# DLRM interaction and top MLP on one core: dense rows moved into spare partitions of the pair tiles, half-word ids, evictions written in runs

## Chip, core and metric

The kernel runs on one core of a Trainium2 chip. The metric is the device time of one execution in microseconds (us). The kernel before was timed in three runs; one further execution was profiled, and its trace is what all rows below come from.

## What is computed

512 samples; each has 26 ids, one for each of 26 embedding tables (seven of them have 1,000 rows, the others 1,250 to 125,000), and a dense vector `r_dense_x` of 128 numbers. All is float32.

```python
e = jnp.stack([tbl_0[ids[:, 0]], ..., tbl_25[ids[:, 25]]], axis=1)   # 512 x 26 x 128
combined = jnp.concatenate([e, r_dense_x[:, None, :]], axis=1)        # 512 x 27 x 128
interact = jnp.einsum('bfd,bgd->bfg', combined, combined)
z = interact[:, triu_i, triu_j]                                       # the 351 pairs f < g
h = jnp.concatenate([z, r_dense_x], axis=1)                           # 512 x 479
h = jnp.maximum(h @ W_top1 + b_top1, 0.0)                             # 512
h = jnp.maximum(h @ W_top2 + b_top2, 0.0)                             # 256
y = h @ W_top3
```

## The kernel before

**Tiles.** The batch is cut into four tiles of 128 samples. The kernel is raw: each engine walks one list of steps made by `plan()`, and semaphores hold the engines together. So the order on each engine is fixed by that list, and an engine that waits at a step holds up everything behind it.

**Seven small tables (prologue).** For each of the seven 1,000-row tables, SP loads its 512 ids, sent to 125 partitions (L295, tile `arrivals`, called `hot_ids_b` in the code, 250 KB of int32), and the table itself, 500 KB in two DMAs of 112 and 13 partitions (L304). A table's load may start when the table two before it has been split (`table_lo_done`). ACT copies the table to `table_hi` (L368), DVE subtracts to get `table_lo` (L469), DVE builds seven one-hot matrices by comparing ids with row numbers (L485), ACT the eighth (L380, L385), and PE multiplies tables by one-hots (L595, L597; bank `h_bank` or `ht_bank`, alternating). ACT moves the result, one slot of all 512 samples, into `combined_t` (L403).

**Nineteen big tables.** POOL issues one indirect DMA for each tile and table, 76 in all (L355), in the order of tiles and, in a tile, of six groups of 4, 4, 4, 4, 2 and 1 tables. Tile t+2's gathers reuse tile t's buffer. PE transposes a group into a slot bank (L610), ACT moves it to `combined_t` (L420). In `plan()`, `take` puts these transposes between the steps of the tile before.

**Pair products.** `combined_t` is laid out as [128 partitions (the dimension d), tile, k (32), j (4), slot (32)]. Sample j*32+k of a tile has its 27 vectors next to each other in the last axis. One PE product takes four samples (stationary 128 columns, moving 4 x 26 columns, L631), and gives their dot products on four diagonal blocks of 32 partitions. Step "dots" is a span of 8 such products into two PSUM banks; a tile has four spans, and there are two span buffers, so span m+2 waits until span m has been moved out. Each span is moved out by 16 small copies (`move_dots`): DVE takes two of the four samples' blocks (L284), ACT the other two (L431); each has 4 copies per block, one for each quarter q of the 26 columns (7, 7, 7 and 5 of them). They go to `pairs`, [128, 7 chunks, 128 samples], where quarter q lies in partitions 32q to 32q+26; the 5 partitions behind stay zero (one row is 1.0, for the bias).

**First layer.** Step "split" waits for both engines' moves; ACT copies `pairs` to `pairs_hi` in three parts (L439) and DVE subtracts to get `pairs_lo` (L507). The same is done with the weights (`w1_hi` L444, `w1_lo` L519) and with the dense input (`x_hi` L411, `x_lo` L493). "layer1" then runs 8 chunks (the dense one first, then the 7 of `pairs`), three products each (L571, L572, L575), into `h_bank`, in four parts with transposes between them. After it come ReLU (L450), "turn" (transposes L659, copy L526) and "layer2" (L678, L535, L537). The last tile's first layer is done in two halves of 256 columns (`last_layer1`), its tail is L455, L670, L543, L691, L549, L699, L555.

**The end of a tile.** For tile 3 the plan is: transposes of its last groups (4 and 5), "turn" of tile 2, the four spans of tile 3, layer 2 of tile 2, and then the halves of the last layer 1.

## Time and profile before

| | us |
|---|---|
| median of 3 runs | 138.16 (137.9 to 138.63) |
| the profiled execution | 137.04 |
| its span in the trace | 135.2 |

| engine | busy us | share of the span |
|---|---|---|
| PE (products) | 109.7 | 81% |
| ACT | 89.4 | 66% |
| POOL | 83.6 | 62% |
| DVE | 79.8 | 59% |

The span runs from the first to the last instruction in the trace; the 1.84 us between 135.2 and 137.04 lie outside it. "Busy" leaves out the issuing of DMAs, and with POOL also the 0.30 us between one gather and the next. The granted clock of PE is given as a share of full speed (1.00 is 2.4 GHz, 0.50 is 1.2 GHz), and the DMA share is the mean over the core's 16 DMA engines. In a list of instructions in order of time, the bracket at a row's end is how long the engine had been idle before it and who ended the idle time. A wait for several semaphores is put down to the one that came last by the profile, also where that engine had long been done.

### The profile page before, as it was taken

The numbers are of one execution on the slowest core, as the hardware profiler recorded it, in microseconds if no ns is written. First come the engines' busy times: TensorE is split into PE (matmuls) and PEld (weight loads), VectorE is DVE, ScalarE is ACT, GpSimd is POOL, SyncE is SP. The second block draws the span as 40 slices with busy tenths as digits, with TensorE's granted clock in tenths as the row PEclk, the third lists the DMA queues.
The fourth block names the chain that finished last, engine by engine and source line by source line (L and its number), as shares of the span: only waits on it lengthen the run. The fifth ranks groups of instructions, "written<-read, shape, count | busy, mean of one in ns | idle before, by whom it ended". The sixth has DMA issues, their size and how long they took to land.

```text
span 135.2 us, 1985 instructions
## 1 busy us (share of the span) xinstructions
PE 109.7 (81%) x641; PEld 92.4 (68%) x641; DVE 79.8 (59%) x227; ACT 89.4 (66%) x210; POOL 83.6 (62%) x83
## 2 busy tenths in 40 slices
PE   5908973969859498966299999879999999898992
PEld 5807751846738387955278989668997778787980
DVE  6066293897674895679830699600896603987222
ACT  4070336689786999999744699864899763997110
POOL 3787878888778889787878777777877810000000
PEclk9985699999999999999959999999999999999999
DMA  3797675667799247921212111211221200000000
GB/s 63 202 248 182 187 220 152 159 190 193 153 252 295 75 133 231 273 82 40 58 39 58 57 40 58 62 40 58 58 56 44 61 24 0 0 5 0 0 0 1
DMA packets 6694, 13.69 MB, mean 101 GB/s; under 512 B 1794, under 2 KB 2566, under 8 KB 6684
## 3 DMA queue, kind: packets, MB, share of 16 engines
q1 hardware_dynamic: 4252, 8.58, 23.3%
q0 software_dynamic: 2432, 4.99, 13.1%
q8 instruction: 5, 0.08, 0.3%
q14 instruction: 5, 0.04, 0.1%
HBM read 13.56 MB, written 0.00 MB: 100 GB/s over the span
## 4 chain that ended last, share of the span: by engine, by line
PE 48%; ACT 19%; DMA 14%; issue 9%; DVE 6%; SPq 2%; ACTq 0%
PE dot_span L631 15%; DMA arrivals<-tbl 14%; ACT pairs L431 10%; PE h_bank L571 5%; PE h_bank L575 5%; PE h_bank L572 5%; PE slot_bank L610 4%; DVE pairs L284 4%; ACT combined_t L420 4%; PE ht_bank L595 3%; PE ht_bank L597 3%; PE h_bank L595 2%; PE h_bank L597 2%; ACT one_hot L385 1%; DVE one_hot L485 1%
## 5 line engine op out<-in xcount | busy, mean ns | idle before, releaser
L355 POOL DMA_INDIRECT gathered<-tbl,idx x76 | 82.9, 1090 | 24.1 <-issue 22.2
L284 DVE COPY pairs<-dot_span 27x56 f32<-27x56 f32 (+1 forms) x128 | 31.0, 242 | 17.9 <-PE dot_span L631 16.0
L431 ACT ACTIVATE pairs<-dot_span 27x56 f32<-27x56 f32 (+1 forms) x128 | 32.7, 256 | 6.5 <-PE dot_span L631 4.8
L631 PE MATMUL dot_span<-combined_t 128*128 128x104 f32 x256 | 31.4, 276 | 3.0 <-DVE pairs L284 1.3
L631 PEld LDWEIGHTS dot_span<-combined_t 128*128 128x128 f32 x256 | 29.8, 192 | 5.0 <-DVE pairs L284 3.9
L420 ACT ACTIVATE combined_t<-slot_bank 128x512 f32<-128x512 f32 (+2 forms) x24 | 20.5, 899 | 5.4 <-PE slot_bank L610 5.3
L485 DVE TENSOR_SCALAR one_hot<-arrivals,row_numbers 125x512 fp32r<-125x512 int32 x49 | 20.1, 480 | 3.6 <-DMA arrivals<-hot_ids 3.6
L595 PE MATMUL h_bank<-one_hot,table_hi 125*128 125x512 f32 x32 | 14.8, 461 | 6.5 <-DVE table_lo L469 3.9
L469 DVE TENSOR_TENSOR table_lo<-arrivals,table_hi 125x1024 fp32r<-125x1024 f32 (+1 forms) x8 | 8.7, 1092 | 13.2 <-ACT table_hi L368 10.7
L571 PE MATMUL h_bank<-w_hi,pairs_hi 128*128 128x512 f32 (+1 forms) x28 | 11.5, 410 | 5.1 <-issue 3.7
L595 PE MATMUL ht_bank<-one_hot,table_hi 125*128 125x512 f32 x24 | 10.0, 415 | 5.6 <-ACT one_hot L385 4.8
L368 ACT ACTIVATE table_hi<-arrivals 125x1024 fp32r<-125x1024 f32 (+1 forms) x8 | 7.5, 953 | 10.4 <-DMA arrivals<-tbl 7.0
L597 PE MATMUL h_bank<-one_hot,table_lo 125*128 125x512 f32 x32 | 13.9, 436 | 0.0
L595 PEld LDWEIGHTS h_bank<-one_hot,table_hi 125*128 125x128 f32 x32 | 7.0, 218 | 9.1 <-DVE table_lo L469 4.1
L610 PE MATMUL slot_bank<-ident,gathered 128*128 128x128 f32 x76 | 11.7, 278 | 0.9 <-ACT combined_t L420 0.9
L610 PEld LDWEIGHTS slot_bank<-ident,gathered 128*128 128x128 f32 x76 | 9.6, 145 | 3.1 <-ACT combined_t L420 1.1
L575 PE MATMUL h_bank<-w_hi,pairs_lo 128*128 128x512 f32 (+1 forms) x28 | 11.1, 398 | 0.0
L572 PE MATMUL h_bank<-w_lo,pairs_hi 128*128 128x512 f32 (+1 forms) x28 | 10.7, 381 | 0.0
L571 PEld LDWEIGHTS h_bank<-w_hi,pairs_hi 128*128 128x128 f32 x28 | 5.6, 201 | 7.1 <-issue 5.8
L595 PEld LDWEIGHTS ht_bank<-one_hot,table_hi 125*128 125x128 f32 x24 | 4.5, 187 | 8.0 <-ACT one_hot L385 6.0
L597 PE MATMUL ht_bank<-one_hot,table_lo 125*128 125x512 f32 x24 | 9.4, 391 | 0.0
L380 ACT ACTIVATE distance<-arrivals,last_rows 125x512 f32<-125x512 int32 x7 | 4.9, 695 | 4.9 <-DMA arrivals<-hot_ids 4.9
(73 smaller groups left out, 119.9 us busy)
## 6 DMA issues: line engine op xcount, KB each, us to landing
arrivals<-tbl SPq DMA_DIRECT2D x7, 448.0 KB
arrivals<-w_pairs SPq DMA_DIRECT2D x7, 256.0 KB, 3.9
arrivals<-hot_ids SPq DMA_DIRECT2D x7, 250.0 KB
gathered<-tbl,idx POOLq DMA_INDIRECT x76, 2.8
w_sb<-w SPq DMA_DIRECT2D x1, 512.0 KB, 5.4
arrivals<-tbl SPq DMA_DIRECT2D x7, 52.0 KB
x_t<-dense_t SPq DMA_DIRECT2D x1, 256.0 KB, 11.9
arrivals<-w_dense SPq DMA_DIRECT2D x1, 256.0 KB, 8.8
```

Source lines behind the costliest of these rows:

```text
L284: last = copy(dst, src)
L355: pool.indirect_dma_start(gathered[:, t % GATHER_RING, n, :], None, tables[GATHERED[n]], bass.IndirectOffsetOnAxis(ap=idx[:, at:at + 1], a ...
L420: act.activation(combined_t[:, i, :, :, lo:hi].rearrange("p k j g -> p g j k"), slot_banks[n % 2][:, 0:g * P].rearrange("p (g j k) -> p g ...
L431: move_dots(lambda d, a: act.activation(d, a, ACT.Copy), i, m, (2, 3)).then_inc(moved_act, 1)
L485: dve.tensor_scalar(one_hot[:, n % HOT_RING, :], hot_ids_b[:, i % IDB_RING, :], row_numbers[CHUNKS[i]][:, c:c + 1], None, ALU.is_equal).th ...
L571: pe.matmul(to, hi, w1_hi[:, c, lo_col:hi_col], start=(n == 0), stop=False)
L572: pe.matmul(to, hi, w1_lo[:, c, lo_col:hi_col], start=False, stop=False)
L575: last = pe.matmul(to, lo, w1_hi[:, c, lo_col:hi_col], start=False, stop=(n == len(parts) - 1))
L595: pe.matmul(bank[:], table_hi[:, r, c * D:(c + 1) * D], one_hot[:, m % HOT_RING, :], start=(c == 0), stop=False)
L597: last = pe.matmul(bank[:], table_lo[:, r, c * D:(c + 1) * D], one_hot[:, m % HOT_RING, :], start=False, stop=(c == CHUNKS[i] - 1))
L610: last = pe.transpose(bank[:, m * P:(m + 1) * P], gathered[:, i % GATHER_RING, lo + m, :], ident[:])
L631: last = pe.matmul(dot_spans[n % 2][:, at:at + QUADS * COLS], combined_t[:, i, k].rearrange("p j s -> p (j s)"), combined_t[:, i, k, :, 1: ...
```

## The change

- **Dense rows in the pair tiles.** The last quarter of the pair columns now starts at column 19 instead of 21 (`first_col`), so all four quarters have 7 columns, and a copy moves 26 partitions instead of 27. Six partitions of each quarter of `pairs` are free in every tile. The host lays the 128 rows of the transposed dense input, and a row of ones for the bias, into an array `x_rows` in that arrangement, and four DMAs load it (each 6 partitions of 14 KB). The dense chunk of the first layer, `x_hi`, `x_lo`, their steps and the two memsets of `pairs` go. Layer 1 has 7 chunks of 3 products.
- **`pairs` for every tile.** `pairs` has four buffers, so the waits of "dots" for `pairs_lo_done` and for the memsets go. ACT's first "split" waits for `x_rows`.
- **Half-word ids.** The small tables' ids come as int16 (125 KB a table instead of 250 KB), in a tensor of their own.
- **Evictions in runs.** The copies of L284 and L431 run through the 8 samples innermost (8 neighbouring elements are written, and read at a distance of 104 elements in PSUM); before, they ran through the 7 columns innermost (read next to each other, written 128 elements apart). L420 runs through the tables of a group innermost (4, 2 or 1 neighbouring elements written, read 128 apart); before, it read in order and wrote 128 apart. L403 and L414 run through j instead of k innermost (written 32 apart, read 32 apart; before, written 128 apart and read in order).
- **Loads.** Weight chunks 0, 1 and 2 are loaded right behind the last table without a wait, then `x_rows`, then chunks 3 and 4 when table 5 has been split, 5 and 6 when table 6 has.
- **Descriptor memory.** `dynamic_dma_scratch_size` is 8192; before, it was left at its default, 16384.

```diff
-L1_PARTS = [(0, 1), (1, 4), (4, 6), (6, W_CHUNKS)]
+L1_PARTS = [(0, 1), (1, 3), (3, 5), (5, QCOLS)]
...
-def quad_cols(q):
-    return min(QCOLS, COLS - q * QCOLS)
+def first_col(q):
+    return min(q * QCOLS, COLS - QCOLS)
...
-        pairs = sb("pairs", [P, QCOLS, P])
+        pairs = sb("pairs", [P, TILES, QCOLS, P])
...
+        hot_ids_b = sb("hot_ids_b", [ROW_PARTS, IDB_RING, B], i16)
...
         def hot_slot(i):
-            return combined_t[:, :, :, :, i].rearrange("p t k j -> p t j k")
+            return combined_t[:, :, :, :, i]
         def by_batch(ap):
-            return ap.rearrange("p (t j k) -> p t j k", t=TILES, j=QUADS)
+            return ap.rearrange("p (t j k) -> p t k j", t=TILES, j=QUADS)
...
-                    at = q * QCOLS + j * COLS
-                    src = span[j * QUAD:j * QUAD + SLOTS, :, 0:BANK_GROUPS * QUADS * COLS].rearrange(
-                        "p b (k c) -> p b k c", k=BANK_GROUPS)[:, :, :, at:at + n]
+                    at = first_col(q) + j * COLS
+                    src = span[j * QUAD:j * QUAD + COLS, :, 0:BANK_GROUPS * QUADS * COLS].rearrange(
+                        "p b (k c) -> p b k c", k=BANK_GROUPS)[:, :, :, at:at + QCOLS].rearrange("p b k c -> p c b k")
                     k = j * QUAD + m * SPAN_ROWS
-                    dst = pairs[q * QUAD:q * QUAD + SLOTS, 0:n, k:k + SPAN_ROWS].rearrange(
-                        "p c (b k) -> p b k c", b=SPAN_BANKS)
+                    dst = pairs[q * QUAD:q * QUAD + COLS, t, :, k:k + SPAN_ROWS].rearrange(
+                        "p c (b k) -> p c b k", b=SPAN_BANKS)
...
+            load_weights([0, 1, 2])
+            for q in range(QUADS):
+                sp.dma_start(pairs[(q + 1) * QUAD - SPARE:(q + 1) * QUAD], x_rows[q]).then_inc(x_rows_in, 16)
             sp.wait_ge(table_lo_done, tables_split(N_HOT - 1))
-            load_weights([0, 1])
...
+            load_weights([3, 4])
+            sp.wait_ge(table_lo_done, tables_split(N_HOT))
+            load_weights([5, 6])
...
-                    act.activation(combined_t[:, i, :, :, lo:hi].rearrange("p k j g -> p g j k"),
-                                   slot_banks[n % 2][:, 0:g * P].rearrange("p (g j k) -> p g j k", g=g, j=QUADS),
+                    act.activation(combined_t[:, i, :, :, lo:hi],
+                                   slot_banks[n % 2][:, 0:g * P].rearrange("p (g j k) -> p k j g", g=g, j=QUADS),
...
-                    if m == 0 and i == 0:
-                        act.wait_ge(pads_done, 3)
-                    elif m == 0:
-                        act.wait_ge(pairs_lo_done, PARTS * i)
...
-        "hot_ids": np.ascontiguousarray(a["ids"].T[ONE_HOT]),
+        "hot_ids": np.ascontiguousarray(np.ascontiguousarray(a["ids"].T[ONE_HOT]).view(np.int16)[:, ::2]),
...
-    nc = bacc.Bacc("TRN2", target_bir_lowering=False, num_devices=1)
+    nc = bacc.Bacc("TRN2", target_bir_lowering=False, num_devices=1, dynamic_dma_scratch_size=8192)
```

**PE, tile 2, behind the second group of tile 3's transposes.** Before (`x_hi` and `x_lo` are the dense chunk; the brackets are the semaphores it waits for):

```order
L610 MATMUL slot_bank1<-ident,gathered 128x128 [waits rows_in1_1,slots_filled]
L610 MATMUL slot_bank1<-ident,gathered 128x128 x3
L571 MATMUL h_bank<-w1_hi,x_hi 128x512 [waits h1_done]
L572 MATMUL h_bank<-w1_lo,x_hi 128x512
L575 MATMUL h_bank<-w1_hi,x_lo 128x512
L571 MATMUL h_bank<-w1_hi,pairs_hi 128x512 [waits pairs_hi_done,h1_done]
L572 MATMUL h_bank<-w1_lo,pairs_hi 128x512
L575 MATMUL h_bank<-w1_hi,pairs_lo 128x512 [waits pairs_lo_done]
```

and now:

```order
L591 MATMUL slot_bank1<-ident,gathered 128x128 [waits rows_in1_1,slots_filled]
L591 MATMUL slot_bank1<-ident,gathered 128x128 x3
L552 MATMUL h_bank<-w1_hi,pairs_hi 128x512 [waits pairs_hi_done,h1_done]
L553 MATMUL h_bank<-w1_lo,pairs_hi 128x512
L556 MATMUL h_bank<-w1_hi,pairs_lo 128x512 [waits pairs_lo_done]
```

The three dense products, which had nothing to wait for in `pairs_hi`, are gone; between the groups of transposes stand the same products of `pairs` as before.

**SP, the loads behind table 6.** Before:

```order
L304 DMA arrivals<-tbl 13x1024
L316 DMA arrivals<-w_dense 128x512
L316 DMA arrivals<-w_pairs 128x512 [waits table_lo_done]
L316 DMA arrivals<-w_pairs 128x512
L316 DMA arrivals<-w_pairs 128x512 [waits last_hot_built,hot_built] x2
L316 DMA arrivals<-w_pairs 128x512 [waits last_hot_built,hot_built,table_lo_done]
```

and now:

```order
L307 DMA arrivals<-tbl 13x1024
L318 DMA arrivals<-w_pairs 128x512 x3
L322 DMA pairs<-x_rows 6x3584 x4
L318 DMA arrivals<-w_pairs 128x512 [waits table_lo_done]
L318 DMA arrivals<-w_pairs 128x512
L318 DMA arrivals<-w_pairs 128x512 [waits table_lo_done]
L318 DMA arrivals<-w_pairs 128x512
```

Three weight chunks and the four loads of `x_rows` now stand behind the last table with no wait of SP before them.

## Rows read from the trace of the kernel before

**Rows 1.** The page's chain that ended last: shares of the span by engine.

```profile
PE 48%; ACT 19%; DMA 14%; issue 9%; DVE 6%; SPq 2%; ACTq 0%
```

**Rows 2.** Stretches of the prologue: busy us (count) of each engine, PE clock, DMA share, GB/s.

```profile
36.00:37.00 1.00, 1.00 (x6) 0.84 (x5) 0.04 (x1) 0.21 (x2) 0.94 (x1) 1.00 0.32 111
37.00:39.00 2.00, 1.55 (x7) 0.94 (x5) 0.92 (x1) 2.00 (x3) 1.39 (x3) 1.00 0.97 277
```

**Rows 3.** ACT in order of time: the split of table 2.

```profile
21.34 1.06 ACT L368 ACTIVATE table_hi<-arrivals 125x1024 fp32r<-125x1024 f32 x1 [3.18 <-PE ht_bank L597]
```

**Rows 4.** POOL in order of time: the first gather, two long ones, the last.

```profile
2.82 1.10 POOL L355 DMA_INDIRECT gathered<-tbl,idx  x1 [1.25 <-DMA idx<-ids]
...
44.60 2.09 POOL L355 DMA_INDIRECT gathered<-tbl,idx  x1 [0.30 <-issue]
...
49.84 3.56 POOL L355 DMA_INDIRECT gathered<-tbl,idx  x1 [0.30 <-issue]
...
107.60 0.94 POOL L355 DMA_INDIRECT gathered<-tbl,idx  x1 [0.30 <-issue]
```

**Rows 5.** DVE in order of time, beside those two long gathers.

```profile
44.56 1.23 DVE L469 TENSOR_TENSOR table_lo<-arrivals,table_hi 125x1024 fp32r<-125x1024 f32 x1 [2.48 <-PE ht_bank L597]
...
49.56 0.62 DVE L493 TENSOR_TENSOR x_lo<-x_t,x_hi 128x512 fp32r<-128x512 f32 x1
50.11 2.47 DVE L519 TENSOR_TENSOR w_lo<-arrivals,w_hi 128x512 fp32r<-128x512 f32 x4
```

**Rows 6.** The gathers' line, 107 to 109 us: from issue to landing.

```profile
DMA to landing us min/median/max: 2.5/3.1/3.7
```

**Rows 7.** PE in order of time: tile 3's last transposes, then its four spans.

```profile
110.89 0.49 PE L610 MATMUL slot_bank<-ident,gathered 128*128 128x128 f32 x3
...
112.46 3.82 PE L631 MATMUL dot_span<-combined_t 128*128 128x104 f32 x32
116.84 4.13 PE L631 MATMUL dot_span<-combined_t 128*128 128x104 f32 x32 [0.57 <-ACT pairs L431]
```

**Rows 8.** ACT in order of time, tile 3: its 32 moves, then the split.

```profile
114.53 8.65 ACT L431 ACTIVATE pairs<-dot_span 27x56 f32<-27x56 f32 x32 [2.12 <-PE dot_span L631]
123.21 1.14 ACT L439 ACTIVATE pairs_hi<-pairs 128x128 fp32r<-128x128 f32 x3
```

**Rows 9.** Groups by line and shape: count, busy us, mean ns, idle before.

```profile
L431 ACT ACTIVATE pairs<-dot_span 27x56 f32<-27x56 f32 x96 | 25.3, 264 | 6.1 <-PE dot_span L631 4.8
L284 DVE COPY pairs<-dot_span 27x56 f32<-27x56 f32 x96 | 23.9, 249 | 17.5 <-PE dot_span L631 16.0
L420 ACT ACTIVATE combined_t<-slot_bank 128x512 f32<-128x512 f32 x16 | 17.1, 1081 | 3.6 <-PE slot_bank L610 3.4
...
L284 DVE COPY pairs<-dot_span 27x40 f32<-27x40 f32 x32 | 7.1, 222 | 0.4
...
L526 DVE COPY h_t<-ht_bank 128x512 f32<-128x512 f32 x3 | 2.1, 691 | 5.1 <-PE ht_bank L659 5.0
...
L450 ACT ACTIVATE h<-h_bank 128x512 f32<-128x512 f32 x3 | 1.8, 597 | 3.3 <-PE h_bank L575 3.3
```

**Rows 10.** PE in order of time, second half of the last layer 1.

```profile
126.43 0.28 PE L571 MATMUL slot_bank<-w_hi,x_hi 128*128 128x256 f32 x1
126.79 0.28 PE L571 MATMUL slot_bank<-w_hi,pairs_hi 128*128 128x256 f32 x1
```

**Rows 11.** PE in order of time: products that ended a long idle time.

```profile
10.51 0.79 PE L595 MATMUL h_bank<-one_hot,table_hi 125*128 125x512 f32 x1 [3.85 <-DVE table_lo L469]
...
23.78 0.50 PE L595 MATMUL ht_bank<-one_hot,table_hi 125*128 125x512 f32 x1 [2.44 <-ACT one_hot L385]
...
66.78 0.48 PE L571 MATMUL h_bank<-w_hi,pairs_hi 128*128 128x512 f32 x1 [3.68 <-issue]
```

**Rows 12.** Two stretches in the columns of Rows 2.

```profile
9.50:16.00 6.50, 5.49 (x13) 4.33 (x14) 2.48 (x5) 1.80 (x3) 4.94 (x5) 0.50 0.75 191
67.50:70.50 3.00, 3.00 (x9) 2.22 (x9) 1.39 (x2) 1.53 (x3) 2.39 (x3) 0.50 0.15 44
```

117 lines of the change are left out of this document (51 added, 66 removed).

## The prediction, made before the changed kernel was run

> **What bounds the kernel now.** I read the chain that ended last first. It gives PE 48% of the span, ACT 19% and DMA 14% [rows 1], so no single engine is the answer and the kernel has to be read stage by stage. In the prologue (the first third) the DMA share goes up and down in waves: stretches at 0.31 to 0.32 of the 16 engines (five of them) with 111 GB/s, and then stretches near 1 with 277 GB/s [rows 2]. 0.31 is 5/16, and I read it as the ids' loads, whose 125 partitions divide by five and by nothing else up to 16; a table's load stands behind its ids on the same queue. ACT waits for these loads: 3.18 us at the split of table 2 [rows 3]. The row puts it down to PE, but PE had finished with the buffer (table 0's) long before; of that step's two conditions only the load is left.
>
> Second, and more important, POOL. Its 76 gathers run one after another from 2.82 to 108.5 us, each 0.94 us and 0.30 us of issue, with no wait for anybody that is worth naming [rows 4]. The last one starts at 107.60, lands 2.5 us later, at 110.1 [rows 6], and PE transposes its rows at the end of the piece that starts at 110.89 [rows 7]: 0.9 us of slack in 135. Undisturbed, 76 x 1.245 = 94.6 us would end at 97.4; the other 11.1 us are long gathers. The long ones stand beside DVE's subtractions, which read two SBUF operands: 2.09 us beside L469, 3.56 us beside L493 and four of L519 [rows 4, 5].
>
> Third, the tail. Tile 3's four spans start at 112.46. Two span buffers make PE wait for the moves (0.57 us before the third span), the moves end at 123.2 [rows 7, 8], then come the two halves of the last layer 1, the second from 126.43 to 129.3 (8 chunks of 0.36) [rows 10], and 6 us of chain to the end.
>
> **The change, part by part.** The sum is made against the profiled execution, 137.04 us (span 135.2 and 1.84 around it), and then moved to the median, which stands 1.12 above it.
>
> *Half-word ids.* A table's 250 KB at 111 GB/s are 2.2 us; halved, 1.1 us less if the rate holds, nothing if it is the number of packets that costs. Three id loads lie ahead of table 2, so 3.3 us by the upper bound, against the 3.18 us that ACT waits. I take 3 us of prologue, bounds 0 and 5 (later tables' waits may go too). The one-hots and the ACT distance read int16 instead of int32, same element counts; no row of int16 is there, taken as equal.
>
> *Evictions.* Before, each element was written 512 bytes from the last one. By shape [rows 9]: ACT moves 128x512 in 1081 ns that way (L420), and 128x512 next to each other, also out of PSUM, in 597 ns (L450); DVE does 128x512 in order in 691 ns (L526). So ACT pays 484 / 512 = 0.95 ns per element for the scatter. DVE's two scattered shapes, 249 ns for 56 elements and 222 for 40, give 27 / 16 = 1.69 ns an element and a fixed 154; in order it is (691 - 154) / 512 = 1.05. Now the runs are written in order, 8 or 4 long, but PSUM is read 416 or 512 bytes apart, of which no row exists. Bounds: as fast as in order, 264 - 56 x 0.95 = 211 ns on ACT and 154 + 56 x 1.05 = 213 on DVE; or the cost follows the stride to the read side, and the 264 and 249 ns stay. I take the first: the write of a whole run is what the scattered form lacked, and the two engines, whose clocks differ, pay nearly the same for 56 scattered elements (264 and 249), which looks like the shared memory that they write to. The fourth copy of each block grows from 40 to 56 elements, which is in these figures already. L403 and L414 are scattered before and after; taken as equal.
>
> The Trainium skill speaks against this step: "SBUF — State Buffer", Door 1: The DMA port swizzle, has 16-byte lines in SBUF but 8-byte lines in PSUM, and says that non-contiguous patterns in PSUM slow matmuls. Read for ACT and DVE too, the strided read would be the dear side; it is the rival that ends slower, below. No row here reads PSUM with a stride.
>
> *Dense rows.* Twelve products of 128x512 fewer in tiles 0 to 2: they ran while PE waited for the split anyway, worth nothing. In the last tile, half 0's three also ran ahead of the split, worth nothing; half 1's three lie on the path: 126.43 to 126.79, 0.36 us [rows 10]. `x_hi`, `x_lo` and two memsets go; `x_lo` (0.62 us) is part of the block that held POOL up [rows 5], so 0.6 us of that goes. The rest of them lay beside waits of their engines.
>
> *x_rows and the weights.* 344 KB on few partitions and three earlier weight chunks stand behind table 6. The first split, which stands before the product at 66.78 [rows 11], needs `x_rows`: at 111 GB/s, the rate of the few-engine stretches [rows 2], they take 3.1 us, and even the first weights are split only at 50.1 [rows 5], 16 us before that. The weights' order in which they are needed is kept. Hidden; if a chunk were late, ACT would stand at `weights_hi` with the last small table's eviction queued behind it, at most by those 3.1 us, which POOL's stage would then hide.
>
> *Smaller descriptor memory.* No row prices it. At most POOL would have to wait once for an older gather to land, 2.5 us [rows 6]; POOL waits for no landing now, so 0.
>
> *What comes late next.* Everything up to here makes PE and ACT some 3 us earlier at tile 0 and more after it (each span's 8 moves 0.4 us less, each full L420 0.5 us less). POOL is not made earlier by any of it, except by fewer stalls. With 0.9 us of slack, the middle of the program becomes POOL's: PE will stand at the transposes of tile 3's groups. So the gain of prologue and middle is what POOL lets through:
> - POOL's last gather: 107.60 less 0.6 (x_lo), and a little for two subtractions that hit gathers badly; I take 0.8, range -2.5 to +1 because it is a matter of phase. It lands at 106.8 + 2.5 = 109.3. One transpose 0.27 (rows 7 has three in 0.49, overlapped), ACT's 128x128 copy about 0.3 (211 ns for 56 elements), hand-overs 0.2: the spans start at 110.1 instead of 112.46: -2.4.
> - The spans: before, 2.05 + 4 x 2.15 + waits = 10.75 us, bound by moves. With moves of 1.8 us a span PE is the bound: 4 x 2.05 + 1.85 = 10.05: -0.7. Layer 2 of tile 2 then ends before the last moves do, hidden as now.
> - Half 1: -0.36.
>
> Sum: 137.04 - 2.4 - 0.7 - 0.36 = 133.6, and with 1.12 for the median **134.7 us**.
>
> **Rivals.**
> 1. *The moves cost the same.* For it: the open side above. Then -0.7 becomes +0.2 (the 56-element fourth copies), 135.6. It leaves POOL in charge.
> 2. *PE's clock falls while it waits for POOL.* In this trace the clock went to 0.50 around idle times of 3.85 and 3.68 us, and not after one of 2.44 [rows 11], and stayed there for stretches of 3 and of 6.5 us [rows 12]. Between two groups of four gathers POOL takes 5.0 us, and PE has as little as 6 products of 512 columns (0.24 each, twice the 0.12 of rows 10) and 4 transposes (0.5), 1.9 us: 3.1 us idle. If the clock is low when the last spans start, they pay half of such a stretch, 1.5 to 3.3 us: 136.2 to 138.0, about 137.3. Against: 3.1 lies under both falls.
> 3. *Strided PSUM reads are dear (slower).* The moves of 16 spans, 8 in a row on each engine, are 128 copies on the path of ACT and DVE. If each takes 0.027 us more than the 0.264 now, they eat the 3 us of prologue and 0.36 of tail, and ACT, not POOL, ends last. It decides from 0.29 us a copy on. At 0.31 us it is 128 x 0.046 - 3.4 = +2.5, 140.7; at 0.35 us 145.8. I put it at 141.
> 4. *The ids do not get faster* (packets, not bytes). Then PE gains from the evictions alone, some 1.5 us a tile, still enough to use up POOL's slack: about 135. With rival 1 as well, the gain is the tail and a little: 137.2.
> 5. *POOL's stalls shrink by more than I took*, since DVE's subtractions shift against the gathers: down to 132.6.
>
> **Chances.** Forecast 0.50; moves the same 0.13; clock 0.18; dear reads 0.07; ids no faster 0.06; fewer stalls 0.06. The range leaves out the dear reads and part of the clock's upper end: 132.8 to 138.0. A change under 0.5% (0.7 us) can't be told from none, so "same" is 137.5 to 138.9. Faster: forecast, moves the same, ids, fewer stalls, and 0.07 of the clock case, 0.82. Same: 0.09, all clock. Slower: dear reads and the clock's and the descriptor memory's worst, 0.09.
>
> **What the profile after would show.** Right: stretches at DMA share 0.31 about half as long, table 2's split near 18 us; L422 (was L431) near 211 ns and L415 (was L420) near 600 ns for four tables; PE idle at L591 for several us in tiles 1 to 3, the longest before tile 3's later groups; POOL's last gather at 105 to 108.6 and still the last to be waited for; 10.05 us from the first span's product to the last split. Wrong: POOL's last gather far from 106.8, or PE reaching tile 3's last group after it has landed; copies over 0.3 us; a clock of 0.50 in the last spans.

## The result and the profile after

The kernel after took 131.44 us in the median against 138.31 of the kernel before on the same chip: ratio 0.9495, 95% interval 0.9453 to 0.9536. The forecast of 134.7 was right in its sign and 3.3 us too high, and 131.44 lies below its range. The profiled execution took 131.49 us, with a span of 129.7 (before 137.04 and 135.2). Single executions of one kernel lie up to several per cent apart: medians below take all of them, ratios and their intervals only those within 1.5% of the fastest.

The page's chain that ended last, by engine, as in [rows 1]:

```profile
POOL 60%; issue 18%; PE 12%; DMA 3%; DVE 3%; POOLq 1%; ACT 1%
```

PE led this chain with 48% before. Now it runs back through POOL's gathers almost to the program's start (POOL and "issue", mostly the 0.30 us between two gathers, are 78%). This is the forecast's main claim, but a chain names only the path that ended last, and not how close the next one was: the experiments below show it to be close.

POOL and PE in order of time at the end of the gathers, to hold beside [rows 4, 7] (start, us, what, and in brackets the idle time before it):

```profile
104.97 0.94 POOL L353 DMA_INDIRECT gathered<-tbl,idx  x1 [0.30 <-issue]
...
103.85 0.63 PE L591 MATMUL slot_bank<-ident,gathered 128*128 128x128 f32 x4 [1.53 <-DMA gathered<-tbl,idx]
107.03 0.41 PE L591 MATMUL slot_bank<-ident,gathered 128*128 128x128 f32 x2 [1.17 <-DMA gathered<-tbl,idx]
107.59 0.30 PE L591 MATMUL slot_bank<-ident,gathered 128*128 128x128 f32 x1 [0.16 <-DMA gathered<-tbl,idx]
108.37 3.82 PE L612 MATMUL dot_span<-combined_t 128*128 128x104 f32 x32
112.34 3.79 PE L612 MATMUL dot_span<-combined_t 128*128 128x104 f32 x32 [0.15 <-DVE pairs L287]
```

PE waits for tile 3's last three groups, 2.9 us together (in tiles 1 and 2 it waits for a gather once, 0.97 us), and tile 3's spans start 3.40 us behind the start of POOL's last gather. Before, the two stood 4.86 us apart.

The copies by line and shape, as in [rows 9]:

```profile
L422 ACT ACTIVATE pairs<-dot_span 26x56 f32<-26x56 f32 x128 | 26.8, 209 | 8.5 <-PE dot_span L612 7.0
L287 DVE COPY pairs<-dot_span 26x56 f32<-26x56 f32 x128 | 26.5, 207 | 20.1 <-PE dot_span L612 18.4
L415 ACT ACTIVATE combined_t<-slot_bank 128x512 f32<-128x512 f32 x16 | 9.4, 594 | 7.3 <-PE slot_bank L591 7.2
L415 ACT ACTIVATE combined_t<-slot_bank 128x128 f32<-128x128 f32 x4 | 1.6, 394 | 0.2
```

209 and 207 ns (forecast 211 and 213), and 594 ns (forecast about 600): as fast as copies in order, although PSUM is read with a stride. L415 with one table only (394 ns, before 431) has runs of one element and gained little. The forecast named the Trainium skill's rule that non-contiguous patterns in PSUM slow matmuls ("SBUF — State Buffer", Door 1: The DMA port swizzle), read for ACT and DVE as a rival. Here it is not so for their reads.

### The profile page after: what moved, and what is told of

Same layout as the page of the kernel before. It is cut to its first block, busy times and chain, and to the rows that moved or that the text cites. A ratio compares the mean times of both kernels' runs of the same rounds, so it can differ in the third digit from the quotient of the medians.

```text
span 129.7 us, 1943 instructions
## 1 busy us (share of the span) xinstructions
PE 107.3 (83%) x626; PEld 90.5 (70%) x626; DVE 73.5 (57%) x223; ACT 75.4 (58%) x208; POOL 80.9 (62%) x83
## 3 DMA queue, kind: packets, MB, share of 16 engines
q1 hardware_dynamic: 4156, 7.76, 23.4%
## 4 chain that ended last, share of the span: by engine, by line
POOL 60%; issue 18%; PE 12%; DMA 3%; DVE 3%; POOLq 1%; ACT 1%
POOL gathered L353 60%; PE dot_span L612 5%; DVE pairs L287 2%; DMA gathered<-tbl,idx 2%; DMA idx<-ids 1%; PE ht_bank L670 1%; POOLq L157 1%; PE h_bank L552 1%; PE h_bank L556 1%; PE slot_bank L556 1%; PE slot_bank L552 1%; PE slot_bank L553 1%; PE h_bank L553 1%; ACT pairs L422 0%; PE ht_bank L665 0%
## 5 line engine op out<-in xcount | busy, mean ns | idle before, releaser
L353 POOL DMA_INDIRECT gathered<-tbl,idx x76 | 80.1, 1055 | 24.2 <-issue 22.9
L287 DVE COPY pairs<-dot_span 26x56 f32<-26x56 f32 x128 | 26.5, 207 | 20.1 <-PE dot_span L612 18.4
L612 PE MATMUL dot_span<-combined_t 128*128 128x104 f32 x256 | 30.7, 275 | 2.3 <-DVE pairs L287 1.2
L422 ACT ACTIVATE pairs<-dot_span 26x56 f32<-26x56 f32 x128 | 26.8, 209 | 8.5 <-PE dot_span L612 7.0
L478 DVE TENSOR_SCALAR one_hot<-hot_ids_b,row_numbers 125x512 fp32r<-125x512 int16 x49 | 20.3, 485 | 2.2 <-DMA hot_ids_b<-hot_ids 2.2
L415 ACT ACTIVATE combined_t<-slot_bank 128x512 f32<-128x512 f32 (+2 forms) x24 | 12.3, 530 | 11.1 <-PE slot_bank L591 10.7
L576 PE MATMUL h_bank<-one_hot,table_hi 125*128 125x512 f32 x32 | 15.4, 483 | 3.3 <-DVE table_lo L462 2.6
L591 PE MATMUL slot_bank<-ident,gathered 128*128 128x128 f32 x76 | 12.2, 280 | 4.3 <-DMA gathered<-tbl,idx 3.8
L552 PE MATMUL h_bank<-w_hi,pairs_hi 128*128 128x512 f32 (+1 forms) x28 | 11.7, 416 | 4.4 <-ACT pairs_hi L432 4.4
L578 PE MATMUL h_bank<-one_hot,table_lo 125*128 125x512 f32 x32 | 14.4, 451 | 0.0
L556 PE MATMUL h_bank<-w_hi,pairs_lo 128*128 128x512 f32 (+1 forms) x28 | 10.9, 391 | 0.0
L553 PE MATMUL h_bank<-w_lo,pairs_hi 128*128 128x512 f32 (+1 forms) x28 | 10.7, 381 | 0.0
L578 PEld LDWEIGHTS h_bank<-one_hot,table_lo 125*128 125x128 f32 x32 | 7.4, 232 | 1.5
## 6 DMA issues: line engine op xcount, KB each, us to landing
arrivals<-w_pairs SPq DMA_DIRECT2D x7, 256.0 KB, 11.7
w_sb<-w SPq DMA_DIRECT2D x1, 512.0 KB, 12.4
```

What stands on the lines that cost most here:

```text
L287: last = copy(dst, src)
L353: pool.indirect_dma_start(gathered[:, t % GATHER_RING, n, :], None, tables[GATHERED[n]], bass.IndirectOffsetOnAxis(ap=idx[:, at:at + 1], a ...
L415: act.activation(combined_t[:, i, :, :, lo:hi], slot_banks[n % 2][:, 0:g * P].rearrange("p (g j k) -> p k j g", g=g, j=QUADS), ACT.Copy).t ...
L422: move_dots(lambda d, a: act.activation(d, a, ACT.Copy), i, m, (2, 3)).then_inc(moved_act, 1)
L478: dve.tensor_scalar(one_hot[:, n % HOT_RING, :], hot_ids_b[:, i % IDB_RING, :], row_numbers[CHUNKS[i]][:, c:c + 1], None, ALU.is_equal).th ...
L552: pe.matmul(to, hi, w1_hi[:, c, lo_col:hi_col], start=(c == 0), stop=False)
```

## Experiments

In most kernels three numbers tell the story: when tile 0's spans start, when POOL's last gather starts, and when tile 3's spans start. All are from the profiled execution.

| kernel | median, us | tile 0's spans | last gather | tile 3's spans | span |
|---|---|---|---|---|---|
| before | 138.31 | 52.24 | 107.60 | 112.46 | 135.2 |
| after | 131.44 | 50.65 | 104.97 | 108.37 | 129.7 |
| after, measured again | 131.27 | 50.80 | 104.42 | 107.92 | 129.2 |
| all copies scattered | 138.88 | 51.97 | 106.07 | 115.05 | 137.6 |
| moves scattered | 136.06 | 50.88 | 103.30 | 112.47 | 135.0 |
| ids int32 | 135.79 | 55.97 | 103.45 | 112.91 | 134.2 |
| after, four gathers fewer | 131.17 | 50.87 | 99.11 | 108.28 | 129.6 |
| before, copies in runs | 132.45 | 50.90 | 106.64 | 110.06 | 131.7 |
| the same with int16 ids | 134.30 | 46.07 | 106.66 | 110.39 | 132.0 |
| x_rows behind all weights (e3) | 133.55 | 54.44 | 103.98 | 110.93 | 132.2 |
| x_rows later still (e5) | 132.74 | 47.92 | 106.93 | 111.53 | 132.8 |
| x_rows later, weights too (e6) | 134.29 | 45.67 | 104.75 | 108.88 | 130.2 |
| x_rows by tile | 131.81 | 49.31 | 106.12 | 109.72 | 132.6 |
| the same, four gathers fewer | 125.86 | 48.44 | 101.64 | 105.38 | 126.7 |
| x_rows by tile, six subtractions more | 131.51 | 47.38 | 103.13 | 106.66 | 128.0 |
| after, halved subtractions | 130.34 | 50.16 | 102.50 | 106.74 | 128.0 |
| x_rows by tile, halved subtractions | 130.21 | 45.55 | 103.38 | 107.09 | 128.4 |

Not all rows come from one chip. The kernel before, measured beside them, took 136.49 to 138.31 us, so a difference between two rows of under some 1.5 us shows nothing unless the text says that the two stood side by side.

Where POOL is late, the fifth column is the fourth plus 3.4 to 3.7. Where it is more, PE and ACT are late. PE's own pace shows where it waits for no gather: with the copies in runs tile 3's spans then start 17.8 us behind tile 2's (90.47 and 108.28 in e4_no_gathers, 88.92 and 106.74 in v1_half_subtractions). From 87.58 in the kernel after that gives 105.4, so POOL cost 3.0 us there; from 89.55 in its second profile it gives 107.4 against 107.92, so POOL cost 0.6. The span is the fifth plus 21.3 wherever the copies write in runs, the dense chunk is gone and the clock is full, plus 21.6 with the dense chunk, and plus 22.5 to 22.7 with scattered copies.

### The copies

```diff
-                                   slot_banks[n % 2][:, 0:g * P].rearrange("p (g j k) -> p k j g", g=g, j=QUADS),
+                                   slot_banks[n % 2][:, 0:g * P].rearrange("p (g j k) -> p g j k", g=g, j=QUADS),
```

This is one of the lines of e1_scattered; the others go back in the same way. In e1m_moves_scattered only `move_dots` goes back.

> The kernel after, but all copies that move results into combined_t and pairs run in the order of the kernel before (each element is written 128 or 512 bytes from the last). Shapes and counts stay. Theory A (POOL's gathers set the start of tile 3's spans, 108.4 us in the trace, and PE and ACT come only some 3 us behind it: PE's waits for gathers in tile 3 are 1.53 + 1.17 + 0.16 us): copies back at 264/249 ns and 1081 ns take up to 4 us per tile from ACT, more than the 3 us in hand, so ACT is the bound again; last gather's start stays near 105, spans start near 111 and last 10.8 instead of 9.6: 135.0. Theory B (the gain of the middle is POOL's alone): spans start at 108.4 as now, only they get longer: 132.7. Theory C (the copies are no faster for the order of loops, the gain came from elsewhere): 131.4.

> The kernel after with only the moves from the span banks into pairs (ACT's and DVE's 16 each per tile and span) in the order of before; the slot banks' copies stay in runs. All copies scattered cost 7.5 us (138.88 to 131.4), of which 1.25 lie behind the start of tile 3's spans. Theory I (ACT's time per tile decides: 32 moves x 0.055 = 1.8 us of moves, 4 x 0.49 + 0.23 = 2.2 us of slot copies, both lose in the same way until POOL's bound covers them): moves alone cost 1.25 behind the spans' start and 1 to 2 in front of it: 133 to 134.5. Theory J (moves carry it all): 137 and more.

PE in order of time, e1_scattered, the first spans of tiles 1, 2 and 3, then POOL's last gather:

```profile
75.77 1.93 PE L612 MATMUL dot_span<-combined_t 128*128 128x104 f32 x16
...
95.36 1.93 PE L612 MATMUL dot_span<-combined_t 128*128 128x104 f32 x16
...
115.05 3.82 PE L612 MATMUL dot_span<-combined_t 128*128 128x104 f32 x32
...
106.07 0.94 POOL L353 DMA_INDIRECT gathered<-tbl,idx  x1 [0.30 <-issue]
```

From tile 1's first span to tile 2's it is 19.6 us, and 19.7 to tile 3's. In the kernel after the first step is 17.4:

```profile
70.15 1.93 PE L612 MATMUL dot_span<-combined_t 128*128 128x104 f32 x16
...
87.58 1.93 PE L612 MATMUL dot_span<-combined_t 128*128 128x104 f32 x16
```

POOL needs 19 x 1.245 = 23.7 us for a tile. PE starts its spans some 50 us in and catches up with POOL tile by tile, and the two meet at tile 3. With scattered copies PE never gets there: tile 3's spans start 9 us behind the last gather. So the scattered order costs about 138.88 - 131.44 = 7.4 us. Theory A was right that POOL is not the bound then, and too cheap by 4 us. That ACT is the bound fits (its moves at 262 ns and its slot copies at 1083 are what got longer) but was not tested alone. With the moves alone scattered the step is 18.7 and the time 136.06: moves some 4.6 of the 7.4, theory I's mechanism with a larger price. That is the condition of my first rival, which had 0.9 us for it.

The same part alone, added to the kernel before:

> The kernel before with one part of the change alone: copies into combined_t and pairs in runs (read with a stride in PSUM). Moves 264/249 to 210 ns, 1081 to 595 ns. Theory A (POOL's last gather at 107.6 bounds the middle, tile 3's spans can start near 110.5 instead of 112.46 and last 9.7 to 10 us instead of 10.75): 138 - 2 - 1 = 135. Theory F (the middle was set by ACT and PE, and the copies carry the whole gain of the change, as the kernel with scattered copies stood at 138.9): 131.5 to 132.

132.45 against 136.83 beside it, ratio 0.970 (0.960 to 0.980): 4.4 us. Its last gather started at 106.64, tile 3's spans at 110.06, 3.4 behind: POOL is already the bound. Theory A had it 3 us under before, theory F 6: it lies between them. In the same measurement the whole change took 131.27, so with the copies in runs the other parts add 1.2 us (single executions 131.57 to 133.47 and 131.05 to 131.46). Without them they add nothing: e1_scattered took 138.88 against 138.01 of before beside it (ratio 1.017, interval 1.009 to 1.025).

### Is POOL the bound?

In e4_no_gathers the four gathers of tile 3's first group are left out, and PE transposes tile 1's rows in their place:

```diff
                 for g, (lo, hi) in enumerate(GROUPS):
+                    if t == TILES - 1 and g == 0:
+                        continue
```

> The kernel after without the four gathers of tile 3's first group (that group's transposes take tile 1's rows again); PE's work stays the same. POOL ends 4 x 1.245 = 5.0 us earlier. Theory A (POOL sets the start of tile 3's spans, PE and ACT 2.9 us behind): 131.4 - 2.9 = 128.5, spans start near 105.5, no wait for gathers left. Theory B (POOL far ahead of PE and ACT in weight): 126.5. Theory C (POOL is no bound): 131.4.

131.17, no gain. POOL's last gather started at 99.11, but tile 3's spans at 108.28. PE in order of time around tile 0, and the stretch 48 to 52 us (the last three numbers are the clock, the DMA share and GB/s):

```profile
47.39 1.09 PE L593 MATMUL slot_bank<-ident,gathered 128*128 128x128 f32 x4 [4.12 <-DMA gathered<-tbl,idx]
49.99 1.09 PE L593 MATMUL slot_bank<-ident,gathered 128*128 128x128 f32 x4 [1.51 <-DMA gathered<-tbl,idx]
50.87 5.14 PE L614 MATMUL dot_span<-combined_t 128*128 128x104 f32 x32
...
48.00:52.00 4.00, 2.49 (x13) 2.12 (x12) 0.69 (x1) 2.61 (x4) 3.08 (x4) 0.50 0.47 149
```

PE waited 5.6 us for tile 1's first groups, the clock fell to 0.50 (1.2 GHz), and the first 32 products took 5.14 us, not 3.79 (kernel after, at full clock). So tile 2's spans started 2.9 us later than in the kernel after, at 90.47, and PE's own path, with nothing to wait for in tile 3, reached the last spans at 108.28; in the kernel after POOL let them start at 108.37. Theory A's 128.5 had counted on the prologue of the first profile. The kernel after, measured again, shows one like this one's and a wait of only 0.37 us in tile 3:

> The kernel after, unchanged, beside the others of this call. 131.4 as before if its prologue comes out as in its first trace (first span at 50.65 us, gathers' landing 9.4 us at most); 132 to 133 if, as in the experiments so far, the second group of tile 1 lands at 48 to 51 us.

```profile
104.66 0.63 PE L591 MATMUL slot_bank<-ident,gathered 128*128 128x128 f32 x4 [0.37 <-DMA gathered<-tbl,idx]
```

So POOL and PE arrive within 0.6 to 3 us of each other, and taking work off POOL alone shows nothing. The test had to be repeated with another prologue; that is the next section.

### The dense rows' load

The gathers that landed late were issued next to `x_rows`. In the kernel after, a gather issued between 26 and 30 us landed after 9.4 us (median of three), and table 6 was split 9.2 us after its load was issued (before 8.5), ACT in order of time:

```profile
36.99 1.06 ACT L366 ACTIVATE table_hi<-arrivals 125x1024 fp32r<-125x1024 f32 x1 [2.77 <-DMA arrivals<-tbl]
...
48.98 0.63 ACT L437 ACTIVATE w_hi<-arrivals 128x512 fp32r<-128x512 f32 x1 [3.84 <-DMA arrivals<-w_pairs]
49.51 1.03 ACT L401 ACTIVATE combined_t<-h_bank 128x512 f32<-128x512 f32 x1
```

The second row is a weight chunk that landed 16 us after its issue (before, at most 6.7 for a chunk of `w_pairs`), and the third is the last small table's eviction, queued behind it; tile 0's spans follow at 50.65. In the second profile ACT waits 5.18 us at the same place. With `x_rows` loaded only behind that point (e5_x_late, nothing else changed) or not at all (c_ids), that eviction starts at 44.17. So the loads that I had called hidden gave back most of the prologue's gain: table 2 was split 5.8 us earlier than before, tile 0's spans started 1.6 us earlier.

> The kernel after, but SP waits for table 6 to land before it loads weight chunks 0 to 2, and x_rows are loaded last, behind chunk 6. Table 6 took 9.2 us from issue to landing with these loads behind it. Theory A: table 6 is split near 32 instead of 37, the first span starts near 47.5 instead of 50.65, and the end does not move since POOL sets it: 131.4, give or take 1 by which gathers stand beside DVE's subtractions. Theory B (PE and ACT set the end, POOL only seems to): 128.5 to 129.

> The kernel after, but SP issues the four x_rows loads only when PE has transposed tile 1's second group (the last one before tile 0's spans); they are needed 10 us later. Theory D (stretches with a DMA share of 1.0 and only 104 to 151 GB/s belong to x_rows, 344 KB into 24 partitions; they hold up table 6, the weights and the gathers, which landed after 7 to 12 us, and so the first span): table 6 lands at 33 to 35, landings of gathers stay under 6 us, first span at 45 to 47 us; then PE and ACT are 5 us and more ahead, and POOL's last gather near 105 alone sets the end: 131.4, within 1. Theory E (the weights' volume, not x_rows, holds up the rest): first span stays at 50 to 52, 131.5 to 132.5. Theory B (PE sets the end): 127.

> As the kernel with late x_rows, and SP also waits for table 6 to land before it loads weight chunks 0 to 2. Theory D: table 6 is no earlier by more than 1 us, first span within 1 us of the kernel with late x_rows: same time. Theory E: first span 3 us earlier than with late x_rows. By POOL's bound both give 131.4, within 1.

Medians 133.55, 132.74 and 134.29, single executions 129.91 to 134.26, 131.73 to 134.65 and 132.02 to 135.32: no gain. That they are worse than the kernel after (131.27 beside the last two) is not clear of this scatter. Tile 0's spans did start earlier in the last two, at 47.92 and 45.67 (late weights bring 2.2 us of that, theory E's part), but the gathers waited elsewhere, which none of the theories had. PE of e3_late_loads, the same kernel's stretch 44 to 48 us (us, busy us of PE, PEld, DVE, ACT, POOL, clock, DMA share, GB/s), and its gathers issued between 39 and 42 us:

```profile
53.56 1.09 PE L592 MATMUL slot_bank<-ident,gathered 128*128 128x128 f32 x4 [9.99 <-DMA gathered<-tbl,idx]
...
44.00:48.00 4.00, 0.00 (x0) 0.00 (x0) 0.14 (x1) 0.68 (x2) 3.09 (x4) 1.00 1.07 104
...
gathered<-tbl,idx POOLq DMA_INDIRECT x3, 11.9
```

In all three the slowest gathers beside `x_rows` land 10.5 to 12.4 us after their issue, and one group of tile 1 keeps PE waiting for 8 to 10 us. Is it `x_rows`, or the 512 KB of `w_sb` that follow them on the queue? `w_sb` lands 10.9 to 14.2 us after its issue in these three kernels, and 5.4 and 5.8 us after it in before and c_ids, which load it without `x_rows` ahead; before moved 286 to 317 GB/s then. So it is `x_rows`. The DMA share is 1.07 at 104 GB/s, against 0.97 and 277 GB/s in [rows 2]. The 344 KB go into 24 partitions, six next to each other in each quarter. The Trainium skill ("SBUF — State Buffer", Door 1: The DMA port swizzle) says that partitions reach memory through 16 ports chosen by bits 4 to 2 and bit 6 of the partition number, 27.2 GB/s each; by its table these 24 partitions reach four ports, 109 GB/s. The trace's 104 GB/s (96 in e5_x_late from 52 to 56 us, at a share of 1.17) agree, though gathers and other loads are in them. No run here varied the partitions, so the mechanism is argued and only the effect is shown. It would be another price than "at most 3.1 us, hidden": not the load's own time counts, but the gathers that land behind it.

e9_x_by_tile loads a quarter of them for each tile:

```diff
+            def load_x_rows(t):
+                for q in range(QUADS):
+                    sp.dma_start(pairs[(q + 1) * QUAD - SPARE:(q + 1) * QUAD, t], x_rows[q][:, t]
+                                 ).then_inc(x_rows_in[t], 16)
```

> The kernel after, but x_rows are loaded tile by tile, 86 KB each: tile 0's behind weight chunk 6, those of tiles 1 to 3 when PE has transposed the second group of that tile. Theory D (the 344 KB of x_rows go into 24 partitions at some 110 GB/s and hold up everything behind them; with them in one piece, a gather's landing was 8 to 12 us wherever they stood, and PE waited 3.6 to 9.1 us for one group): a quarter of that holds up 0.8 us; landings stay under 6 us, no wait of PE for a gather over 1.5 us in the prologue, first span at 46 to 48. PE and ACT then have 4 us or more in hand and POOL's last gather (start 104 to 105.5) sets the end: 130.5 to 131.4, 131.0. Theory B (POOL is no bound): 127.

> The kernel with x_rows loaded by tile, and without the four gathers of tile 3's first group (its transposes take tile 1's rows again), PE's work unchanged. POOL ends 5.0 us earlier. If the kernel with x_rows by tile is set by POOL, this one is 3 to 5 us faster than that one, 126 to 128. If it is set by PE and ACT (77 us from the first span on, as in the kernels whose PE never waited), no change.

The gathers beside tile 0's quarter landed within 6 us, but PE still waited 3.39 us before tile 0's spans, for a gather issued at 43.03 (in the kernel after 41.00), and the spans started at 49.31, not at 46 to 48. That was this one execution: five other profiles with `x_rows` by tile (six subtractions, t1 to t3 and v2, all below) have them at 45.55 to 48.67. The median is 131.81: nothing gained. Without the four gathers it is 125.86, 5.95 us less, where the kernel after had gained nothing. This shows POOL as the bound of this kernel. Between the two profiles (134.43 and 128.50 us, both 2.6 above their medians) the last gather moves by 106.12 - 101.64 = 4.5 us, tile 3's spans by 4.3, and the 1.6 us that are left are the clock. What makes the medians' difference 1 us more than the gathers' 5.0 was not looked into. PE of e9_x_by_tile in order of time and its clock (the third number from the end in the last two rows):

```profile
105.00 0.63 PE L597 MATMUL slot_bank<-ident,gathered 128*128 128x128 f32 x4 [1.55 <-DMA gathered<-tbl,idx]
108.56 0.57 PE L597 MATMUL slot_bank<-ident,gathered 128*128 128x128 f32 x3 [1.54 <-DMA gathered<-tbl,idx]
109.72 9.39 PE L618 MATMUL dot_span<-combined_t 128*128 128x104 f32 x64
...
110.00:112.00 2.00, 2.00 (x12) 2.00 (x12) 0.32 (x1) 0.00 (x0) 0.00 (x0) 0.51 0.00 0
112.00:114.00 2.00, 2.00 (x14) 2.00 (x13) 0.73 (x4) 0.74 (x4) 0.00 (x0) 0.63 0.00 0
```

64 products took 9.39 us here against 7.76 in the kernel after. This is my second rival, seen in a kernel where PE waits a little more: PE idle for POOL, the clock at half in the last spans, 1.6 us. It did not happen in the profiled execution of the kernel after, whose waits were 1.53 and 1.17. Nor does the length of a wait alone decide it: one of 2.70 us at that place (e11_six_subtractions) left the spans at full clock, 3.82 us for 32 products, and 2.82 and 0.69 us (t1_long_subtractions) did not, 5.22 us.

### The ids

In e2_ids32 the tile and the host's array are int32 again; c_ids is the kernel before with copies in runs and int16 ids.

> The kernel after, with the small tables' ids as int32 (250 KB a table, not 125). Theory A: the prologue gets 3 us later at table 2's split (15.5 to near 18.5) and ACT and PE reach tile 0 up to 3 us later, which is just what PE waits for gathers in tile 3 (2.9 us): 131.4 to 132.5, 132.0. Theory B (half-word ids carried most of the gain): 134 or more. Theory C (packets, not bytes, set an id load's time): table 2's split stays at 15.5 and the time at 131.4.

> The kernel before with two parts of the change, copies in runs and half-word ids; the dense chunk, its loads and the weights' order are the old ones. Beside it the kernel before with copies in runs alone was 4.4 us faster than before (132.45 to 136.83). Theory G (the ids bring 3 us to the prologue, but POOL's last gather at 105 to 106.6 sets the end): 131.5 to 132.5, PE waits 3 us longer for tile 3's gathers. Theory H (the ids are worth their 3 us also at the end, as the kernel after with int32 ids lost 4.4 us): 129.5.

With int32 ids the kernel after takes 135.79, 4.4 us more, the number of theory B: table 2 is split at 20.33 instead of 15.51, table 6 at 42.89 instead of 36.99, and tile 0's spans start at 55.97. POOL ends first (103.45) and PE's path decides. In c_ids, without `x_rows`, half-word ids brought tile 0's spans forward by 4.8 us (46.07 against 50.90) and nothing at the end: 134.3, no better than the 132.45 of b_runs, since there POOL was the bound already. Both profiles have their last gather at 106.6 to 106.7 and tile 3's spans near 110.2, and the profiled executions took 133.78 and 133.47. Theory G is right on the mechanism. The 1.9 us between the medians, measured on different chips, is open.

### What makes a gather long

The forecast put the 11.1 us of long gathers down to DVE's subtractions and took 0.8 us off. Six more subtractions, where DVE is idle otherwise, in the kernel with x_rows by tile:

```diff
+                        for n in range(6):
+                            dve.tensor_tensor(one_hot[:, n, :], w1_raw[0:ROW_PARTS, 4, :],
+                                              w1_hi[0:ROW_PARTS, 0, :].bitcast(f32), ALU.subtract)
```

> The kernel with x_rows loaded by tile, and six subtractions of 125x512 more on DVE (two SBUF operands, result not used) in the 6 us in which DVE sits idle in front of tile 2's spans: 6 x 0.69 = 4.1 us. If subtractions with two SBUF operands hold POOL up, one gather beside them takes 4 to 5 us instead of 0.94, POOL's last gather starts 3.5 us later and the time rises by 3 to 3.6. If the long gathers have another cause: last gather and time unchanged.

131.51, last gather at 103.13: no delay. One gather took 1.09 us, the others 0.94 to 0.95. The theory that 4.1 us of subtractions hold one gather for all that time fell. Three other blocks of DVE work at the same place, profiled once each:

> The kernel with x_rows loaded by tile, and three subtractions of 125x1024 (1.23 us each, two SBUF operands, the shape of the small tables' subtraction) in DVE's idle time before tile 2's spans. In six of 125x512 there, three gathers took 1.09, 0.94 and 0.94 us. If a gather that begins during a subtraction waits for the end of that one instruction, these gathers take 1.2 to 2.1 us each, as beside the table subtractions in the prologue; if the prologue's long gathers come from its DMA traffic, they stay at 0.94 to 1.1.

> The kernel with x_rows loaded by tile, and eight comparisons of 125x512 int16 (the one-hot's operation, 0.41 us each, one SBUF operand) at the same place. In the prologue a gather beside them often takes 1.28 us. If the comparisons do it: 1.28 here too, for two or three gathers. If the prologue's DMA traffic does it: 0.94.

> The kernel with x_rows loaded by tile, and four subtractions of 128x512 in a row at the same place, each with its semaphore wait and signal as those of the weights. Before the change such a block of one and four stretched one gather to 3.56 us. If the form of the block does it (semaphores, 128 partitions): one gather of 2.5 to 3.5 us here, last gather 2 us later. If not: 0.94 to 1.5.

DVE's block in t1 and the two gathers beside it, then the longest gather of t2 and of t3:

```profile
79.22 3.49 DVE L530 TENSOR_TENSOR one_hot<-arrivals,w_hi 125x1024 fp32r<-125x1024 f32 x3
...
80.10 1.16 POOL L360 DMA_INDIRECT gathered<-tbl,idx  x1 [0.30 <-issue]
81.56 1.96 POOL L360 DMA_INDIRECT gathered<-tbl,idx  x1 [0.30 <-issue]
```

```profile
79.91 1.29 POOL L360 DMA_INDIRECT gathered<-tbl,idx  x1 [0.30 <-issue]
```

```profile
84.03 1.24 POOL L360 DMA_INDIRECT gathered<-tbl,idx  x1 [0.30 <-issue]
```

Three instructions in 3.49 us begin at about 79.22, 80.38 and 81.55. The gather at 81.56 begins with the third and is 1.02 us longer than one undisturbed; the one at 80.10 begins near the end of the first, is 0.22 us longer and gets in at the boundary. t2: 0.35 us, the rest of one comparison. t3: 0.3 us, the rest of one 128x512 subtraction. Three other gathers, begun within 0.03 us of the start of one of these instructions, took 0.94 to 0.97 us. So at this place a gather waits at most for the rest of the one DVE instruction during which it begins, and its price is a matter of phase, up to one instruction's length. It rests on one gather for each kind of instruction. The Trainium skill ("SBUF — State Buffer", Who interferes with whom) has subtractions with two SBUF inputs contend with GpSimd's reads alone and infers that they do not hold up descriptor generation. The 1.96 us beside t1's third subtraction speaks against that inference. What t3 did not reproduce is the weights' block before [rows 4, 5], where one gather stood through x_lo and all four w_lo, 3.56 us. In the kernel after, w_lo came in pieces, since w_hi waited for its loads, and the longest gather there took 2.06:

```profile
42.58 2.06 POOL L353 DMA_INDIRECT gathered<-tbl,idx  x1 [0.30 <-issue]
```

Why the prologue's blocks are waited for as a whole, and the same block 40 us later is not, stays open.

### Halved subtractions

If the length of one instruction is the price, shorter ones are cheaper. v1 is the kernel after with each table's subtraction in two halves of 125x512, v2 the one with x_rows by tile:

```diff
-                    dve.tensor_tensor(table_lo[:, i % TABLE_RING, lo:hi], table_raw[:, i % TABLE_RING, lo:hi],
...
+                    step = hi - lo if i == 0 else (hi - lo) // 2
+                    for at in range(lo, hi, step):
+                        part = dve.tensor_tensor(table_lo[:, i % TABLE_RING, at:at + step],
```

> The kernel after, with the subtraction of each small table (125x1024, 1.23 us) as two instructions of 125x512. In the quiet test a gather that began during a subtraction waited for the end of that instruction: 1.02 us beside 125x1024, 0.15 beside 125x512. In the kernel after, the gathers beside the seven table subtractions are 3.1 us longer together than undisturbed. If it is the one instruction that is waited for also in the prologue: POOL's last gather 1 to 2 us earlier (103 to 104), spans start 1 to 1.5 us earlier as far as PE has that in hand: 130.2. If in the prologue a gather waits for the whole run of DVE instructions, as it did beside the weights' block: no change, 131.4.

> The same with x_rows loaded by tile. PE has some 2 us more in hand. If POOL gets 1.5 us faster: 129.5 to 130, unless PE's wait for tile 3's gathers (2 to 3 us) takes the clock to 0.50 where the last spans begin, which cost one profiled run 1.6 us: then 131. If the halves do nothing: 131.1 to 131.8, as that kernel before.

130.34 (129.41 to 131.08) and 130.21 us (128.69 to 131.97). POOL's last gather and tile 3's spans in v1:

```profile
102.50 0.94 POOL L353 DMA_INDIRECT gathered<-tbl,idx  x1 [0.30 <-PE slot_bank L594]
...
106.74 3.82 PE L615 MATMUL dot_span<-combined_t 128*128 128x104 f32 x32
```

The last gather starts 1.9 to 2.5 us earlier than in the two profiles of the kernel after, and PE, whose path is not shorter, lets 1.2 to 1.6 us of it through; in v1 PE waits for no gather of tile 3. The two halves cost DVE 1.29 us instead of 1.23.

Whether the halves did this is not shown. With whole subtractions the last gather started at 103.1 to 106.9 us in thirteen profiles of kernels with the change (103.13 with six subtractions more, 103.30 with the moves scattered, 103.45 with int32 ids), and v2's 103.38 lies inside; v1's 102.50 lies 0.6 us below. Gathers beside the table subtractions were together 2.3 and 2.0 us longer than 0.94 each in v1 and v2, and 2.2 to 5.5 us in the thirteen: the low end, but not outside. The rest of v1's gain comes from gathers beside the weights' subtractions (0.7 us against 2.4 and 1.9), which it leaves as they were. Of the times, before took 136.65 beside v1 and v2; the ratios are 0.956 (0.951 to 0.962) and 0.950 (0.943 to 0.957), against 0.950 and 0.964 of the kernel after in its two measurements and 0.964 of the kernel with x_rows by tile. None of these stood side by side. The halves may bring a microsecond; the runs don't settle it.

## Why the prediction was wrong

By its own sum, in the profiled execution of the kernel after:

| term | forecast | measured | difference |
|---|---|---|---|
| last gather's start | 106.8 | 104.97 | -1.83 |
| from there to tile 3's spans | 3.3 | 3.40 | +0.10 |
| spans, first product to last split | 10.05 | 9.64 | -0.41 |
| from the last split to the end | 11.6 | 11.7 | +0.06 |
| profiled execution to median | +1.12 | -0.05 | -1.17 |

The differences make -3.25, the whole miss. The steps that failed are the first and the last row: POOL's stalls, put at 10.6 us and measured at 8.7, and the 1.12 us added for the median. The mechanism, POOL's last gather setting the start of tile 3's spans, holds in this profile, with less in hand on PE's side than the forecast took.

**The last gather.** POOL's stalls went from 11.4 to 8.7 us, not to 10.6. The reason given for 0.6 us (x_lo leaves the block) was a part of it: beside the weights' and the dense rows' subtractions gathers were together 3.4 us longer than 0.94 each before, and 2.4 after; the block had broken up, because the weights' loads, which I had called hidden, came late. Beside the table subtractions it was 4.6 and 3.4 us, and no cause but phase is shown for that. My range for this term ended at -2.5, and measured it was -2.6 and, the second time, -3.2. In the thirteen profiles with the change and whole subtractions POOL's stalls were 6.7 to 10.7 us and the last gather started at 103.1 to 106.9 us, in the middle at 104.4; the three with before's order of loads have it at 106.6 to 107.6. So the change moved this term by some 2 us, and single executions scatter by up to 2.5 us around that: a term like it deserves a value in the middle of its bounds, and not one near no change. The fifth rival (fewer stalls, down to 132.6) was given 0.06 although it was the open side of the forecast's own term.

**The median.** I added 1.12 us because the profiled execution of before was that much faster than its median. Later runs of before spread from 135 to 141 us; seven of the kernel after's eight lay between 131.0 and 131.5, one at 133.26. The offset was scatter of the kernel before, and it does not go over to another kernel.

**The spans.** A pair of spans took 3.97 us from start to start, not 4.1, and the second pair waited 0.15 us for the moves. The move's price (211 and 213 ns against 209 and 207) was right, though no row had shown a strided read of PSUM: it was the better of two bounds, taken on an argument.

**Half 1 and the tail.** Right: from 12.0 to 11.7.

**The bound and its rule.** Right: POOL's last gather plus 3.4 us sets tile 3's spans. But PE was to stand idle for several microseconds in tiles 1 to 3, and it did so in tile 3 alone, 2.9 us and in the second profile 0.4. Two errors lie there. Of the prologue's 3 us (table 2 even gained 5.8) 1.6 arrived at tile 0's spans: the step that called the early weights and x_rows hidden was wrong. It had named the very place (ACT standing at the weights, the last small table's eviction behind it) with 3.1 us at most; it was 3.84 and 5.18. And the run writes bring 2 us a tile in the middle, whose loss rival 1 priced at nothing. With the moves as dear as before (e1m_moves_scattered) the time was 136.06, near the rival's 135.6, but by luck: its "it leaves POOL in charge" is refuted, since tile 3's spans started at 112.47, 9.2 us behind the last gather.

**Rivals.** Dear strided reads: refuted by the copies' rows. The clock: not in the profiles of the kernel after's last spans, but real with 1.6 us, the low end of the forecast's 1.5 to 3.3, in a kernel whose PE waits as long or a little longer. Ids no faster: refuted, table 2's split came at 15.51 where 18 was expected. POOL's stalls shrinking by more: this is what came, and further than its 132.6, together with the median.

## What to carry to other kernels

- Where two engines' paths end within a microsecond or two, take work off both in one experiment; an experiment on one alone can show no gain and proves nothing about it.
- A load that is needed late is not hidden by that: ask which small transfers land behind it. Here 344 KB into few partitions made gathers land after 9 to 12 us in all four places that were tried, and weights after 16 in the first; cut up by tile, gathers landed within 6 us.
- The offset between one profiled execution and the median is not a property of the change. Make the sum against the profile, and widen the range by the kernel's scatter instead of shifting the forecast.
- Before a small gain is put down to an edit, look at the same term in every profile that does not have the edit. The halved subtractions' last gather, at 102.5 us, is 1.9 us early beside two profiles, and 0.6 us early beside the earliest of thirteen.

## What the runs showed of the hardware

- ACT reads PSUM 416 or 512 bytes apart and DVE 416 bytes apart as fast as the in-order rows lead to expect (209, 594 and 207 ns), while writing SBUF in steps of 512 bytes costs up to 1.8 times as much (1081 ns for 512 elements). Runs of two elements take most of the gain: 409 ns for 256 elements, before 641.
- In tests outside the prologue, a gather that began during a DVE instruction with SBUF operands was longer by up to the rest of it: 1.02 us for 125x1024, 0.3 for a part of 128x512, 0.35 for a part of a one-hot, one gather each.
- While 344 KB went into 24 partitions, the core's DMA moved 96 to 104 GB/s with the engines' share at 1.07 to 1.17, and 512 KB loaded behind them landed after 10.9 to 14.2 us instead of 5.4 to 5.8.
